# A new written-out step order for five instruction streams of a gated cross-attention kernel

## The chip, the cores and the metric

The kernel runs as one program on all 8 cores of one Trainium2 chip (trn2), each core on its own slice of the batch, with no exchange between them. The metric is the device time in microseconds of the slowest core. The time before is the median of 3 runs. A profiled execution is one more run of the same program; its trace gives the instructions of every engine: TensorE (PE), VectorE (DVE), ScalarE (ACT), GpSimd (POOL) and SyncE (SP), which here issues every DMA.

## The reference, cut to what matters

Two gated blocks run one after the other on x (32 x 64 x 512, of which a core has 4 x 64 tokens), with a context ctx of the same shape, all in float32:

```python
x = x + tanh(g_xattn[0]) * L0_xattn(layernorm(x), ctx, ctx)   # 16 heads, 4 "superposed" parts each, softmax attention
x = x + tanh(g_ffn[0])   * L0_ffn(layernorm(x))               # dense 512x512 plus LoRA, and a bias
x = x + tanh(g_xattn[1]) * L1_xattn(layernorm(x), ctx, ctx)   # 8 heads, softmax over features of q, over width of k
x = x + tanh(g_ffn[1])   * L1_ffn(layernorm(x))               # dense 512x512, plus the top-1 of 4 small experts
```

L1_xattn softmaxes its projected queries (steps ql, qs, qp below) and keys (kl), multiplies keys by values to a small context and that by the queries (y), and divides each result by its norm: `out / max(sqrt(sum(out*out)), 1e-12) * g * 8`. L1_ffn is `x @ W_up` plus `lora_B[e] (lora_A[e] x)` for the expert e with the highest gate logit.

## The kernel before, in words

A core's 256 tokens are 4 batches of 64, or 2 pairs of 128 (the partitions). Nothing in the program chooses the order at run time: `build` writes, for each engine, the steps that a list at the top of the file names. `TENSOR`, `VECTOR`, `SCALAR` and `GPSIMD` are the lists of the four compute engines and `LOADS` is the order in which SP issues the loads. The same name in two lists is one step in which first PE makes a result in PSUM and then another engine takes it. Each engine executes its list strictly in order; where a step needs something of another engine, it waits on a semaphore, and all that is behind it in its list waits too. PSUM is 3 wide regions and 2 narrow ones; `place_tiles` gives each step its region from the order of `TENSOR`, and a step waits until the region's last user has been read.

The steps that matter here, the digits being pair or batch and half:

- **kl, kt, kc** (PE, maximum on DVE, exponential on ACT): key logits of block 1, their transposes, the key context; **k, q, v, km, qm, vm**: projections of block 0; **kw, ch/cl**: splits of the k1 weight and of c into a high part (ACT) and a low part (POOL or DVE).
- **sm, mt, ss** (maximum `neg_max` L590 on DVE, its transpose on PE L1040, `max_t` L608 on DVE, the scores L1026 on PE, exponential L847 on ACT), **w, wt, at, o**: the attention of block 0; **ft, f**: its FFN. `o` and `f` end in a gated sum on DVE (L631) and the statistics of the next layernorm.
- **n** (DVE) and **i** (POOL): a layernorm's normalisation and its reciprocal root; `nXY` is norm X of pair Y. **b** (POOL): adds a bias to x. **bi, mx, id** (DVE): gated biases, mixing matrices, rounded identity. **lf**: LoRA folded into wf. **lu**: scales lora_B.
- **xh/xl**: x split into a high part (ACT L801) and a low part (DVE L637 for batches 0 and 2, POOL L423 for 1 and 3). **ql, qs, qp, qt**: query logits, shift and exponential, the product with the reciprocal denominators (POOL L479), the transposes (PE) and their copies into q_t (ACT L793).
- **qw** and **uw**: a weight (q1, wu) rounded on ACT, and its low part `wu_lo` = wu - wu_hi on POOL (L423); uw works on 128 x 2048 numbers.
- **y** (PE L1088, two ACT operations), **sq** (sum of squares on PE L1187, square root on ACT L909), **yn** (DVE: `rnorm` L663 to L665: maximum with a floor, reciprocal, spreading), **rt** (transposes back on PE, product and sum into x3 on DVE), **ut, z, u, zt, ux**: the last FFN; `z` ends in the expert's choice on DVE (L687 to L693), `ux` in the last sums (L782), which SP stores. **uh/ul**: high and low part of its input.
- **vx** (POOL L452, L455): zeroes the v_ext buffer and sets its ones. **th** (ACT L875): the gates' tanh.

The operation that the normalisation of y begins with has SBUF operands on both sides and a constant:

```python
own.link(nc.vector.tensor_scalar(rnorm[:, pair], rnorm[:, pair], NORM_FLOOR, None, ALU.max))
```

What y10 waits for is `g1` and the copies of `qt20`, `qt21`, `qt30` and `qt31`.

Of the kernel before, what the change touches and what calls it, by code (L numbers as in the profile page):

```python
# [48 lines left out]


TENSOR = """
kl00 kl01 kt00 kl10 kt01 kl11 kt10 kl20 kt11 k kl21 kt20 kc0 kl30 kl31 xt0 xt1 kt21 q1 kt31 q0 kt30 km kc1 qm v1 v0
sm00 sm01 vm0 mt00 ss00 sm10 vm1 mt01 sm11 mt10 ss01 ss10 mt11 w0 ss11 sm20 lf0 w1 mt20 wt0 sm21 wt1 sm30 lf1 at0 mt21
o0 ss20 ss21 mt30 sm31 ft0 w2 mt31 f0 ss30 ss31 w3 wt2 wt3 ql00 ql01 at1 qs00 o1 ql10 qs01 qt00 ft1 ql11 qs10 f1 qs11
vo qt01 g0 g1 qt10 ql20 qt11 ql21 qs20 ql30 qs21 ql31 y00 qs30 qt20 qs31 y01 qt21 sq0 qt30 qt31 rt0 y10 y11 ut0 sq1 z0
rt1 u0 zt0 ux00 ut1 ux01 z1 u1 zt1 ux10 ux11
""".split()
VECTOR = """
kw kl00 id sx1 kl01 kt00 kl10 n01 kl11 kl20 sx0 bi n00 kl21 mx k kl30 xt0 kl31 km qm sm00 mt00 sm01 sm10 mt01 mt10
sm11 mt11 sm20 w0 lf0 mt20 wt0 wt1 sm21 mt21 lf1 sm30 o0 n10 mt30 sm31 w2 mt31 f0 n20 xl0 wt2 wt3 ql00 ql01 qs00 o1  # L60
n11 ql10 qs01 ql11 qs10 f1 qs11 n21 g0 xl2 g1 ql20 ql21 qs20 ql30 ql31 qs21 qs30 qs31 yn0 rt0 n30 yn1 z0 rt1 n31 ux00
ux01 z1 ux10 ux11
""".split()
SCALAR = """
th ch0 kw ch1 kl00 kl01 ch2 kl10 kt01 kl11 kt10 ch3 kl20 kt11 kl21 kt20 kc0 xt1 kl30 kl31 q1 kt21 kt31 kt30 q0 km kc1
qm v1 v0 ss00 lu vm0 ss01 ss10 ss11 vm1 w1 at0 qw ss20 ss21 ft0 ss30 ss31 xh0 xh1 w3 at1 qs00 qs01 ft1 qt00 qs10 uw
qs11 vo qt01 xh2 xh3 qt10 qt11 qs20 qs21 y00 qs30 qs31 qt20 y01 qt21 sq0 qt30 qt31 y10 y11 ut0 sq1 uh0 zt0 ut1 uh1 zt1
""".split()
GPSIMD = """
cl0 cl1 i01 cl2 i00 b01 b00 cl3 vx qw b10 i10 i20 xl1 qp00 i11 b11 qp01 qp10 i21 qp11 xl3 qp20 qp21 qp30 qp31 uw i30  # L70
ul0 i31 ul1
""".split()
LOADS = """
c0 scalars k1 wo1 c1 x1 const gate c_t x0 wk part q1 biases la wq lora_up wv wo wv1 lb0 wf wu
""".split()
CONTINUES = {"qs": "ql", "ux": "u", "mt": "sm"}
IN_FIRST_BANK = ("sq", "z", "zt")
# [1217 lines left out]
```

How the kernel before makes its waits and increments, by code:

```python
    def link(self, instruction):  # L185
        self.step(instruction)
        self.engine.wait_ge(self.semaphore, self.done)
# [20 lines left out]
        def wait_full(engine, step):  # L209
            engine.wait_ge(full[REGION[tile_of(step)]], FILLED[step])
# [1 line left out]
        def wait_read(engine, tile):  # L213
            engine.wait_ge(free[REGION[tile]], TURN[tile] + 1)
# [141 lines left out]
        @block.sync  # L357
# [19 lines left out]
                    load(name, whole[name][:], t[name])  # L377
                if name in ("c0", "c1"):
                    load(name, c[:, int(name[1])], rows_of("c", int(name[1])))
                if name in ("x0", "x1"):
                    load(name, x[:, int(name[1])], rows_of("x", int(name[1])))
                if name == "scalars":
                    load(name, scalars[:], t[name].to_broadcast([P, SCALARS_W]))
                if name == "biases":
                    load(name, biases[:], t[name].to_broadcast([P, BIASES_W]))
                if name == "wo1":
                    sp.wait_ge(wo1_zeroed, 1)
                    for k in range(2):
                        sp.dma_start(wo1_t[columns(k, DH), :, columns(k, DH)], t["wo1"][columns(k, DH)]).then_inc(loaded["wo1"], 16)
            for step in steps("ux"):
                pair, side = (int(d) for d in number(step))
                if side == 0:
                    sp.wait_ge(half_out, nth(step) // 2 + 1)
                else:
                    wait_read(sp, tile_of(step))
# [14 lines left out]
            def all_done():  # L410
                pool.wait_ge(*last)
```

## Time and profile before

| what | value |
|---|---|
| median of 3 runs | 168.93 us (168.44 to 168.99) |
| the profiled execution | 169.12 us |
| its span on the slowest core, core 0 | 167.3 us |
| spans of the eight cores | 164.8 to 167.3 us |
| PE busy | 147.8 us, 88% |
| VectorE busy | 102.3 us, 61% |
| ScalarE busy | 79.8 us, 48% |
| POOL busy | 47.6 us, 28% |
| chain that ended last | PE 71%, VectorE 13%, ScalarE 6%, DMA 3% |

The span runs from the first to the last instruction of a core. The chain is followed back from the last instruction, each step to what released it. PEclk is the TensorE clock granted, as a share of 2.4 GHz; 0.5 is its lower level, 1.2 GHz. All times in the rows are microseconds from the span's start, unless marked ns.

### The profile page before, as it was taken

The numbers are of one execution on the slowest core, as the hardware profiler recorded it, in microseconds if no ns is written. First come the engines' busy times: TensorE is split into PE (matmuls) and PEld (weight loads), VectorE is DVE, ScalarE is ACT, GpSimd is POOL, SyncE is SP. The second block draws the span as 40 slices with busy tenths as digits, with TensorE's granted clock in tenths as the row PEclk, the third lists the DMA queues.
The fourth block names the chain that finished last, engine by engine and source line by source line (L and its number), as shares of the span: only waits on it lengthen the run. The fifth ranks groups of instructions, "written<-read, shape, count | busy, mean of one in ns | idle before, by whom it ended". The sixth has DMA issues, their size and how long they took to land.

```text
span 167.3 us, 3044 instructions; the slowest of 8 cores (164.8 to 167.3 us)
## 1 busy us (share of the span) xinstructions
PE 147.8 (88%) x1170; PEld 109.1 (65%) x1170; DVE 102.3 (61%) x171; ACT 79.8 (48%) x132; POOL 47.6 (28%) x54
## 2 busy tenths in 40 slices
PE   7369799999999999999799968999799980999993
PEld 6148588488856888868366655566576670569792
DVE  0186580960008997549887359598978919606622
ACT  3435970356499934561214171267834793042300
POOL 3523059200000000000205040368733698023320
PEclk9956999999999999999999999999999999579968
DMA  4799200999100000510000050000000000000001
GB/s 83 194 280 302 95 4 0 312 283 316 47 4 0 0 0 6 178 76 0 4 0 0 4 215 35 0 4 2 0 4 0 0 2 0 4 2 0 31 31 63
DMA packets 4206, 10.80 MB, mean 65 GB/s; under 512 B 1216, under 2 KB 1984, under 8 KB 3424
## 3 DMA queue, kind: packets, MB, share of 16 engines
q1 hardware_dynamic: 4192, 10.61, 20.7%
q8 instruction: 9, 0.15, 0.4%
q14 instruction: 5, 0.04, 0.1%
HBM read 10.08 MB, written 0.52 MB: 63 GB/s over the span
## 4 chain that ended last, share of the span: by engine, by line
PE 71%; DVE 13%; ACT 6%; issue 4%; DMA 3%; SPq 0%; POOL 0%; ACTq 0%; DVEq 0%
PE ps_narrow L947 8%; PE ps_narrow L933 8%; PE ps_wide L926 7%; PE ps_narrow L1088 6%; PE ps_narrow L983 4%; PE ps_wide L941 4%; PE ps_wide L1203 3%; PE ps_wide L1026 3%; DVE attn L622 3%; DMA k<-in_k_dram 3%; PE ps_wide L1070 2%; PE ps_narrow L1002 2%; DVE rnorm L663 2%; PE ps_narrow L926 2%; PE ps_wide L955 2%
## 5 line engine op out<-in xcount | busy, mean ns | idle before, releaser
L479 POOL TENSOR_TENSOR q_exp<-q_exp,q_rden 128x1024 f32<-128x1024 f32 x8 | 15.3, 1920 | 15.7 <-DVE q_rden L657 15.7
L818 ACT ACTIVATE ke<-ps_wide,neg_max_k 128x512 f32<-128x512 f32 x16 | 10.8, 687 | 12.2 <-DVE neg_max_k L568 12.2
L847 ACT ACTIVATE probs<-ps_wide 128x1024 f32<-128x1024 f32 x8 | 8.0, 1025 | 17.3 <-PE ps_wide L1033 17.3
L423 POOL TENSOR_TENSOR q_l<-q,q_h 128x512 fp32r<-128x512 f32 x1 | 1.3, 1271 | 52.0 <-issue 52.0
L568 DVE TENSOR_REDUCE neg_max_k<-ps_wide 128x2 f32<-128x1024 f32 x8 | 9.8, 1219 | 9.8 <-PE ps_wide L966 9.8
L560 DVE SCALAR_TENSOR_TENSOR kz_lo<-ps_wide,const,kz_hi 64x512 fp32r<-64x512 f32 x8 | 5.7, 747 | 12.7 <-ACT kz_hi L809 12.6
L926 PE MATMUL ps_wide<-const,ke 128*128 128x128 f32 x64 | 9.5, 298 | 2.4 <-ACT ke L818 2.4
L856 ACT ACTIVATE q_exp<-ps_wide 128x1024 f32<-128x1024 f32 x8 | 8.2, 1026 | 6.8 <-PE ps_wide L1070 6.8
L590 DVE TENSOR_REDUCE neg_max<-ps_wide 128x16 f32<-128x1024 f32 x8 | 9.8, 1220 | 2.6 <-PE ps_wide L1013 2.5
L926 PEld LDWEIGHTS ps_wide<-const,ke 128*128 128x128 f32 x64 | 8.3, 156 | 4.6 <-issue 2.2
L654 DVE TENSOR_REDUCE q_den<-q_exp 128x16 f32<-128x1024 f32 x8 | 9.7, 1209 | 1.2 <-ACT q_exp L856 1.2
L965 PE MATMUL ps_wide<-c_split,k_h 128*128 128x512 f32 x16 | 7.8, 485 | 2.6 <-DVE k_l L705 2.6
L1088 PE MATMUL ps_narrow<-q_t,g_t 128*64 128x256 f32 x64 | 10.1, 477 | 0.0
L648 DVE TENSOR_REDUCE q_max<-ps_wide 128x16 fp32r<-128x1024 f32 x8 | 9.5, 1203 | 1.0 <-PE ps_wide L1062 0.9
L793 ACT ACTIVATE q_t<-ps_wide 128x1024 f32<-128x1024 f32 x8 | 8.1, 1024 | 3.2 <-PE ps_wide L926 2.4
L926 PE MATMUL ps_wide<-const,q_exp 128*128 128x128 f32 x64 | 8.5, 276 | 1.0 <-POOL q_exp L479 0.9
L793 ACT ACTIVATE ke_t<-ps_wide 128x1024 f32<-128x1024 f32 x7 | 7.1, 1028 | 4.3 <-PE ps_wide L926 2.5
L663 DVE TENSOR_SCALAR rnorm<-rnorm 128x8 f32<-128x8 f32 x2 | 4.1, 2050 | 8.1 <-ACT rnorm L909 8.1
L926 PEld LDWEIGHTS ps_wide<-const,q_exp 128*128 128x128 f32 x64 | 7.0, 142 | 2.5 <-issue 2.3
L442 POOL TENSOR_TENSOR rstd<-mv,eps 128x1 f32<-128x1 f32 x8 | 1.7, 207 | 24.5 <-DVE mv L490 15.2
L1061 PE MATMUL ps_wide<-q_h,x_split 128*128 128x512 f32 x16 | 7.1, 445 | 1.5 <-issue 1.5
L1088 PEld LDWEIGHTS ps_narrow<-q_t,g_t 128*64 128x64 f32 x64 | 5.4, 173 | 4.3 <-issue 3.3
(156 smaller groups left out, 363.5 us busy)
## 6 DMA issues: line engine op xcount, KB each, us to landing
wk_t<-in_wk_dram SPq DMA_DIRECT2D x1, 1024.0 KB, 10.3
wq_t<-in_wq_dram SPq DMA_DIRECT2D x1, 1024.0 KB, 6.2
wv_t<-in_wv_dram SPq DMA_DIRECT2D x1, 1024.0 KB, 8.8
wo_t<-in_wo_dram SPq DMA_DIRECT2D x1, 1024.0 KB, 11.4
wf_t<-in_wf_dram SPq DMA_DIRECT2D x1, 1024.0 KB, 4.8
wu_t<-in_wu_dram SPq DMA_DIRECT2D x1, 1024.0 KB, 4.7
biases<-in_biases_dram SPq DMA_DIRECT2D x1, 514.0 KB, 10.2
c<-in_c_dram SPq DMA_DIRECT2D x2, 256.0 KB, 4.1
```

The lines of the kernel that those rows point to most:

```text
L479: signal(nc.gpsimd.tensor_tensor(*queries_and_denominators(buffer), ALU.mult), q_prob_ready[buffer])
L568: nc.vector.tensor_reduce(neg_max_k[:, b, 2 * u:2 * u + 2], region(step)[:], AX.X, ALU.max, negate=True).then_inc(kmax_ready, 1)
L590: own.link(nc.vector.tensor_reduce(neg_max[:, b, u], region(step)[:].rearrange("p a (x k) -> p (a x) k", k=S), AX.X, ALU.max, negate=True))
L648: nc.vector.tensor_reduce(q_max[:, buffer], region(step)[:].rearrange("p n (h d) -> p (n h) d", d=DH), AX.X, ALU.max, negate=True).then_in ...
L654: own.link(nc.vector.tensor_reduce(q_den[:, buffer], by_head(q_exp[buffer][:]), AX.X, ALU.add))
L793: empty(step, nc.scalar.activation(dst, src, ACT.Copy))
L818: exp = nc.scalar.activation(ke[:, u, jj], region(step)[:, jj], ACT.Exp, bias=neg_max_k[:, b, 2 * u + jj:2 * u + jj + 1], accum_out=den_k[ ...
L856: empty(tile_of(step), nc.scalar.activation(q_exp[buffer][:], flat(region(tile_of(step))[:]), ACT.Exp))
L926: mm = nc.tensor.transpose(tile[:, columns(j)], src(j), ident)
L933: mm = nc.tensor.matmul(tile[:, columns(n, TOK)], w[:, k, columns(2 * int(number(step)) + n)], rhs[:, k, :], start=k == 0, stop=k == KC - 1)
L947: mm = nc.tensor.matmul(tile, lhs[:, k, :], rhs[:, k, :], start=k == 0, stop=k == KC - 1)
L1088: mm = nc.tensor.matmul(tile[columns(b, S), 0:D // 2], g_t[:, pair, b, j, :], q_t[:, b, j, columns(side, D // 2)], start=j == 0, stop=j == ...
```

## The change

The five lists are written anew. Every list has the same steps as before, on the same engines, and no function is touched, so each instruction is the same and only its place in its engine's order differs; a few steps get another PSUM region. The moves by list:

- **TENSOR**: kc0 ahead of kt20; kl30 behind kl31, xt0 and xt1; w0 ahead of mt11; mt20 ahead of w1; ft0 and w2 ahead of sm31, and mt31 behind f0; qt30 ahead of sq0.
- **VECTOR**: kl01 ahead of sx1; mx and id behind kl11; bi and sx0 ahead of n01; k, kl31, xt0, kl30 in that order; mt20 ahead of lf0; lf1 ahead of mt21; z1 ahead of ux01.
- **SCALAR**: th behind ch2 in the middle of the kl steps; kt11, kl20, kc0, kl21, kt20 in that order; kt21, kl31, q1, kl30; lu ahead of v0; qw behind ss01; vm1 ahead of ss11; xh3 ahead of xh2; sq1 ahead of ut0.
- **GPSIMD**: vx first; b00 ahead of b01; i10 ahead of qw; b11 ahead of i11; uw ahead of qp20 instead of behind qp31.
- **LOADS**: const, c1, x1, wk, c_t, gate, x0, biases, part and q1 in that order; wv and wo1 ahead of la, lb0 and wv1 ahead of wf, wo behind wf.

```diff
--- before.py
+++ after.py
@@ -49,29 +49,29 @@
 
 
 TENSOR = """
-kl00 kl01 kt00 kl10 kt01 kl11 kt10 kl20 kt11 k kl21 kt20 kc0 kl30 kl31 xt0 xt1 kt21 q1 kt31 q0 kt30 km kc1 qm v1 v0
-sm00 sm01 vm0 mt00 ss00 sm10 vm1 mt01 sm11 mt10 ss01 ss10 mt11 w0 ss11 sm20 lf0 w1 mt20 wt0 sm21 wt1 sm30 lf1 at0 mt21
-o0 ss20 ss21 mt30 sm31 ft0 w2 mt31 f0 ss30 ss31 w3 wt2 wt3 ql00 ql01 at1 qs00 o1 ql10 qs01 qt00 ft1 ql11 qs10 f1 qs11
-vo qt01 g0 g1 qt10 ql20 qt11 ql21 qs20 ql30 qs21 ql31 y00 qs30 qt20 qs31 y01 qt21 sq0 qt30 qt31 rt0 y10 y11 ut0 sq1 z0
+kl00 kl01 kt00 kl10 kt01 kl11 kt10 kl20 kt11 k kl21 kc0 kt20 kl31 xt0 xt1 kl30 kt21 q1 kt31 q0 kt30 km kc1 qm v1 v0
+sm00 sm01 vm0 mt00 ss00 sm10 vm1 mt01 sm11 mt10 ss01 ss10 w0 mt11 ss11 sm20 lf0 mt20 w1 wt0 sm21 wt1 sm30 lf1 at0 mt21
+o0 ss20 ss21 mt30 ft0 w2 sm31 f0 mt31 ss30 ss31 w3 wt2 wt3 ql00 ql01 at1 qs00 o1 ql10 qs01 qt00 ft1 ql11 qs10 f1 qs11
+vo qt01 g0 g1 qt10 ql20 qt11 ql21 qs20 ql30 qs21 ql31 y00 qs30 qt20 qs31 y01 qt21 qt30 sq0 qt31 rt0 y10 y11 ut0 sq1 z0
 rt1 u0 zt0 ux00 ut1 ux01 z1 u1 zt1 ux10 ux11
 """.split()
 VECTOR = """
-kw kl00 id sx1 kl01 kt00 kl10 n01 kl11 kl20 sx0 bi n00 kl21 mx k kl30 xt0 kl31 km qm sm00 mt00 sm01 sm10 mt01 mt10
-sm11 mt11 sm20 w0 lf0 mt20 wt0 wt1 sm21 mt21 lf1 sm30 o0 n10 mt30 sm31 w2 mt31 f0 n20 xl0 wt2 wt3 ql00 ql01 qs00 o1
+kw kl00 kl01 sx1 kt00 kl10 kl11 mx id kl20 bi sx0 n01 n00 kl21 k kl31 xt0 kl30 km qm sm00 mt00 sm01 sm10 mt01 mt10
+sm11 mt11 sm20 w0 mt20 lf0 wt0 wt1 sm21 lf1 mt21 sm30 o0 n10 mt30 sm31 w2 mt31 f0 n20 xl0 wt2 wt3 ql00 ql01 qs00 o1
 n11 ql10 qs01 ql11 qs10 f1 qs11 n21 g0 xl2 g1 ql20 ql21 qs20 ql30 ql31 qs21 qs30 qs31 yn0 rt0 n30 yn1 z0 rt1 n31 ux00
-ux01 z1 ux10 ux11
+z1 ux01 ux10 ux11
 """.split()
 SCALAR = """
-th ch0 kw ch1 kl00 kl01 ch2 kl10 kt01 kl11 kt10 ch3 kl20 kt11 kl21 kt20 kc0 xt1 kl30 kl31 q1 kt21 kt31 kt30 q0 km kc1
-qm v1 v0 ss00 lu vm0 ss01 ss10 ss11 vm1 w1 at0 qw ss20 ss21 ft0 ss30 ss31 xh0 xh1 w3 at1 qs00 qs01 ft1 qt00 qs10 uw
-qs11 vo qt01 xh2 xh3 qt10 qt11 qs20 qs21 y00 qs30 qs31 qt20 y01 qt21 sq0 qt30 qt31 y10 y11 ut0 sq1 uh0 zt0 ut1 uh1 zt1
+ch0 kw ch1 kl00 ch2 th kl01 kl10 kt01 kl11 kt10 ch3 kt11 kl20 kc0 kl21 kt20 xt1 kt21 kl31 q1 kl30 kt31 kt30 q0 km kc1
+qm v1 lu v0 ss00 vm0 ss01 qw ss10 vm1 ss11 w1 at0 ss20 ss21 ft0 ss30 ss31 xh0 xh1 w3 at1 qs00 qs01 ft1 qt00 qs10 uw
+qs11 vo qt01 xh3 xh2 qt10 qt11 qs20 qs21 y00 qs30 qs31 qt20 y01 qt21 sq0 qt30 qt31 y10 y11 sq1 ut0 uh0 zt0 ut1 uh1 zt1
 """.split()
 GPSIMD = """
-cl0 cl1 i01 cl2 i00 b01 b00 cl3 vx qw b10 i10 i20 xl1 qp00 i11 b11 qp01 qp10 i21 qp11 xl3 qp20 qp21 qp30 qp31 uw i30
+vx cl0 cl1 i01 cl2 i00 b00 b01 cl3 i10 qw b10 i20 xl1 qp00 b11 i11 qp01 qp10 i21 qp11 xl3 uw qp20 qp21 qp30 qp31 i30
 ul0 i31 ul1
 """.split()
 LOADS = """
-c0 scalars k1 wo1 c1 x1 const gate c_t x0 wk part q1 biases la wq lora_up wv wo wv1 lb0 wf wu
+c0 scalars k1 const c1 x1 wk c_t gate x0 biases part q1 wv wo1 la wq lora_up lb0 wv1 wf wo wu
 """.split()
 CONTINUES = {"qs": "ql", "ux": "u", "mt": "sm"}
 IN_FIRST_BANK = ("sq", "z", "zt")
```

## Rows read from the trace of the kernel before

**Rows 1.** The cores view: span and mean granted TensorE clock.

```profile
core 0: 167.3 us, clock 0.944
...
core 4: 167.2 us, clock 0.979
```

**Rows 2.** Windows of core 0: busy us (instructions) by engine, then PEclk, DMA share, GB/s.

```profile
21.40:61.40 40.00, 40.00 (x205) 30.59 (x203) 20.78 (x31) 24.90 (x49) 7.46 (x8) 1.00 0.33 101
...
104.40:120.20 15.80, 15.65 (x131) 10.31 (x129) 13.20 (x22) 9.74 (x11) 9.83 (x10) 1.00 0.01 2
...
133.00:138.50 5.50, 4.52 (x38) 3.46 (x32) 2.01 (x3) 4.90 (x7) 5.50 (x4) 1.00 0.00 1
...
142.50:150.00 7.50, 7.47 (x39) 4.39 (x40) 2.88 (x7) 1.07 (x3) 0.93 (x3) 0.59 0.01 3
...
159.00:162.70 3.70, 3.70 (x21) 3.70 (x21) 1.01 (x5) 0.04 (x1) 0.82 (x1) 0.56 0.11 35
```

**Rows 3.** Chain of waits, core 0: start us, us, what.

```profile
1.64 4.33 DMA k<-in_k_dram
...
21.41 6.94 PE ps_wide L941 x32
...
120.27 1.46 issue
...
131.56 1.90 PE ps_narrow L1088 x16
...
137.76 3.94 DVE rnorm L663
...
142.53 1.08 PE ps_narrow L926 x4
...
143.62 6.13 PE ps_narrow L1088 x32
```

**Rows 4.** Timeline of core 0, VectorE: start us, us, what, idle before.

```profile
23.45 1.48 DVE L502 TENSOR_SCALAR xn<-x,mv,rstd 128x512 f32<-128x512 f32 x1 [0.27 <-POOL rstd L443]
...
91.20 0.41 DVE L608 TENSOR_TENSOR max_t<-ps_wide,const 128x256 fp32r<-128x256 f32 x1
...
94.58 0.75 DVE L631 SCALAR_TENSOR_TENSOR x<-ps_narrow,gate_r,x 128x512 f32<-128x512 f32 x1 [2.96 <-PE ps_narrow L947]
...
120.19 1.44 DVE L637 TENSOR_TENSOR x_split<-xn,x_split 64x512 fp32r<-64x512 f32 x1
...
137.76 3.93 DVE L663 TENSOR_SCALAR rnorm<-rnorm 128x8 f32<-128x8 f32 x1 [3.46 <-ACT rnorm L909]
...
151.34 0.17 DVE L663 TENSOR_SCALAR rnorm<-rnorm 128x8 f32<-128x8 f32 x1 [4.61 <-ACT rnorm L909]
```

**Rows 5.** Timeline of core 0, POOL, same columns.

```profile
23.38 1.26 POOL L463 TENSOR_TENSOR x<-x,biases 128x512 f32<-128x512 f32 x1
...
119.03 2.05 POOL L479 TENSOR_TENSOR q_exp<-q_exp,q_rden 128x1024 f32<-128x1024 f32 x1 [0.62 <-DVE q_rden L657]
...
121.23 1.55 POOL L423 TENSOR_TENSOR x_split<-xn,x_split 64x512 fp32r<-64x512 f32 x1
...
128.02 1.90 POOL L479 TENSOR_TENSOR q_exp<-q_exp,q_rden 128x1024 f32<-128x1024 f32 x1 [5.24 <-DVE q_rden L657]
...
131.57 5.62 POOL L479 TENSOR_TENSOR q_exp<-q_exp,q_rden 128x1024 f32<-128x1024 f32 x3 [1.65 <-DVE q_rden L657]
...
137.15 4.50 POOL L423 TENSOR_TENSOR wu_lo<-wu_t,wu_hi 128x2048 fp32r<-128x2048 f32 x1
```

**Rows 6.** Chain of waits, core 4.

```profile
145.22 5.91 PE ps_narrow L1088 x32
```

**Rows 7.** Timeline of core 0, ScalarE.

```profile
137.62 1.98 ACT L793 ACTIVATE q_t<-ps_wide 128x1024 f32<-128x1024 f32 x2
...
151.13 0.18 ACT L909 ACTIVATE rnorm<-ps_wide 128x8 f32<-128x8 f32 x1
```

**Rows 8.** Timeline of core 0, PE.

```profile
151.24 1.05 PE L1195 MATMUL ps_wide<-gate_t,xn_t 128*128 128x36 f32 x8
```

## The prediction, made before the change was built

> **What bounds the kernel now.** I read the cores view first: the eight cores end between 164.8 and 167.3 us, core 0 at 167.3 and core 4 at 167.2 [rows 1], so a change has to shorten several cores. The profiled execution took 169.12 us, 1.82 more than its span of 167.3; the median of the runs is 168.93, so this execution stands 0.19 above it.
>
> Next the chain of waits. It is TensorE for 71% of the span, and the windows view shows why: from 21.4 to 61.4 us PE is busy 40.00 of 40.00 us, and from 104.4 to 120.2 us 15.65 of 15.80 [rows 2]. Where PE is full, a new order of the same matmuls buys nothing. It can buy where the chain leaves PE: at the head (the k1 load lands after 4.33 us, then softmax maxima up to 21.41), between 76 and 104 us (VectorE), for 1.46 us at 120.27, and once in a striking way at 137.76: VectorE's `rnorm` L663 holds the chain 3.94 us, PE resumes at 142.53, and y10 and y11 take 6.13 us [rows 3].
>
> L663 is a tensor-scalar on 128x8 numbers. The VectorE timeline has it twice: 3.93 us at 137.76 and 0.17 us at 151.34 [rows 4]. Nothing in the operation makes 3.76 us. The POOL timeline has `wu_lo` from 137.15 for 4.50 us, until 141.65 [rows 5]; L663 ends at 141.69. All eight cores show 3.92 to 3.93 us for it. The first normalisation is a second case: n00 (L502, tensor-scalar, SBUF in and out) at 23.45 takes 1.48 us [rows 4] beside POOL's bias addition, 23.38 to 24.64 [rows 5], where n01, with POOL idle, takes 0.54. So the trace says that such an operation waits for POOL's running one to end.
>
> The second loss follows. PE does nothing from 138.4 to 142.5; in the window 142.5 to 150 the granted clock is 0.59, against 1.00 from 133 to 138.5 [rows 2]: most of y10 and y11 runs at 1.2 GHz instead of 2.4. The 32 matmuls take 6.13 us on core 0 [rows 3] and 5.91 on core 4 [rows 6]; y01's 16, at the full clock, take 1.90 [rows 3] and y00's 1.88, so 32 should take 3.8.
>
> **The change part by part.**
>
> *`uw` ahead of qp20.* POOL finishes xl3 at 122.78 (121.23 + 1.55) and starts qp20 at 128.02, because VectorE's denominators are not there earlier [rows 5]. The gap is 5.24 us, `wu_lo` takes 4.50: it ends at 127.28, 0.74 before qp20 is due. ScalarE has `wu_hi` ready at 115.5. In the gap VectorE runs only reductions and reciprocals; reductions beside POOL's q_exp products took their usual 1.2 us and the products their usual 1.90. So the move costs nothing; without the 0.74 us of cover, each us that `wu_lo` is late makes qp20, qt20 and all behind them a us late.
>
> *L663 afterwards.* POOL's last product still ends at 137.19, so L663 starts at 137.76 and takes 0.17. Reciprocal (0.20) and spread (0.43) follow, rt0 starts on PE at 138.75 and ends at 139.35. What is late next is ScalarE: y10 needs all four q_t copies, and the pair of copies from 137.62 takes 1.98, to 139.60 [rows 7]. y10 starts at 139.65 instead of 143.62: **-3.97**. PE's gap shrinks from 4.1 us to two of about 0.35, so I expect the full clock: 3.76 for y10 and y11 instead of 5.91 on core 4: **-2.15** (core 0: -2.37).
>
> *qt30 before sq0 on PE.* qt30 waits for POOL's product, 135.32, as it did; sq0 (0.9 us) then ends at 137.25 instead of 135.6. ScalarE's square root starts at 137.55 anyway, since its table load ends at 137.53. Zero; cover 0.3 us.
>
> *sq1 before ut0 on ScalarE.* The square root for pair 1 has to wait for PE's sq1, which waits for y_sq. Before, the ut0 copy (0.60) ran in that wait, the square root came at 151.13 [rows 7] and z0 on PE at 151.24 [rows 8], rt1 at 152.36. Now the copy comes behind the square root: z0 about 0.65 late, and it ends 0.4 after rt1's old start; u0 and all behind queue on PE: **+0.4** (bounds: 0 and 0.65).
>
> *z1 before ux01 on VectorE.* z1 was never held by ux01. Now ux01 (0.45 us) follows z1's route, whose last step ends 2.41 after z1's start; ux01 ends at 2.9, and zt1, in the same PSUM region, would have started at 2.8: **+0.2** (bounds 0 and 0.45). ux01's store is 3 us later and still ends ahead of the last one.
>
> *sm31 and f0 before mt31 on PE.* f0 no longer waits for VectorE's sm31 maximum (0.16) nor for mt31 (0.30), and ends about 0.35 earlier, 94.2. But VectorE's list keeps mt31 ahead of f0: max_t (0.41 at 91.20 [rows 4]) now waits for PE's mt31 behind f0, at 94.5, and x2 at 94.58 [rows 4] moves to about 95.0. Behind x2 stand the statistics, n20, xl0, the attention divisions and the query maximum, which is on the chain to 103.7: **+0.4** (bounds: -0.35, if VectorE had slack, and +0.7). The swaps w0/mt11, mt20/w1 and lf0/mt20 exchange operations that wait for nothing there: w0's first half needs only ss00, the second half starts after ss01's exponential. Zero.
>
> *xh3 before xh2.* ql20 waits for xl2, on VectorE at 120.19 for 1.44 us [rows 4], which ends when POOL's product of 119.03 to 121.08 [rows 5] is over. xh2 is now ready at 120.65 instead of 120.0, still before 121.08: zero, upper bound 1.3 (below).
>
> *The head.* v_ext's zeroing (2.03 + 0.71 us) goes to POOL's front. POOL is free from 1.83, so it ends at 4.6, and cl0 started at 4.86. kl01's maximum comes 1.2 us earlier, but kt00 and kl10 on PE (11.55 to 15.24) go by kl00's exponential, and they set k's start at 21.41. Loads: c_t, wk, part and x0 land by about 18 in the new order, by summed bytes at the old rate; wf is issued at 67.84 and lands in 4.8, wo behind it by about 77, and o0 needs it at 82.5. If ScalarE needed a second table load (1.28 us) for `th`, it falls in its 2.68 us of idleness before kl00. From k to sm00 PE is full and stays so: I followed kl21, kc0, kt20, kl31, xt0, xt1, kl30 and their copies and found each in time, the closest kt21 (0.5 us), behind kt20's copy at 35.9. Zero, bounds -0.3 and +0.5.
>
> **The sum.** Core 4: 167.2 - 3.97 - 2.15 + 0.4 + 0.4 + 0.2 = 162.1. Core 0: 167.3 - 3.97 - 2.37 + 1.0 = 161.95. The others come out lower. Plus 1.82 outside the span: 163.9; taken against the median, which is 0.19 lower, 163.7. I say **163.8 us**. With the three small additions at their bounds together (-0.35 to +1.8 against +1.0) this case reaches from 162.5 to 164.6.
>
> The Trainium skill, page "SBUF — State Buffer", section "Who interferes with whom", puts the mechanism so: VectorE's second port pair is GpSimd's only one, the pair is an exclusive lock, and whichever starts first holds it for its whole instruction. It counts a VectorE operation with two SBUF inputs as a contender too, against a GpSimd operation that reads SBUF. L663's row agrees. By that page xl2 is a risk of this change, since it has two SBUF inputs: rival C prices it from rows.
>
> **Rivals.**
>
> A. *The clock does not come back.* y10 follows transposes, a square-sum of 2-column matmuls and two short gaps; if the clock falls in them, y10 and y11 still take 5.9: 163.8 + 2.15 = 165.95. For it: the work there is light. Against: from 133 to 138.5 the same work kept 1.00 [rows 2], and on every core it fell only in or behind the 4.1 us in which PE did nothing. 12%.
>
> B. *A fall in the tail on a late core.* Cores 0 and 3 ran u1 at about half clock: core 0's window 159 to 162.7 has 0.56 [rows 2], 3.50 us against 1.98 on the others. If it hits one of the late cores, +1.5: 165.3. 15%.
>
> C. *POOL takes the pair first.* xl2 now asks at 120.65, 0.43 before POOL is free for xl3. If xl3 (1.26 us alone) goes first, ql20 is 1.3 late, on the chain: 165.1. 6%.
>
> D. *Slower: the k1 load.* The 1 MB of wk is now issued at about 3.5 us instead of 6.4, behind c1 and x1. If the queue shares its engines among transfers in flight instead of serving them in order, k1 lands later than its 5.97 [rows 3], and the whole chain with it. It outweighs the 5.1 us gained from a landing at 11.1 on; at 11.7 it would give 169.5. Against: in the load burst at 28.4 us, transfers landed in order of issue. 3%.
>
> E. *The change does not do what it says.* If L663's 3.76 us are not POOL's doing but the square root's result arriving late, nothing is gained and 1.0 is lost: 169.9. Against: the ends agree to 0.04 us in all eight cores. 2%.
>
> **How the numbers follow.** The forecast's own case has 60%, A 12, B 15, C 6, D 3, E 2; the remaining 2 is for losses of under 1 us more than my bounds at the head. The range goes from 162.6 to 166.0, which takes in A, B and C and leaves out D, E and the edge. About 0.3% (0.5 us) is what a measurement here can tell from no change. All cases but D and E are faster by more: faster 0.94, same 0.02 (D with k1 near 11), slower 0.04.
>
> **What would show it.** In the profile after: `wu_lo` on POOL from 122.8 to 127.3, and qp20 not later than 128.0 plus the shift of its stage; L663 at 0.17 both times; y10 about 1.9 us behind L663's start; y10 and y11 in 3.8 us at clock 1.00; z0 0.65 later behind y11's end than the present 1.6; x2 0.4 later; k's start within 0.5 of 21.4. I am wrong if y10 and y11 stay at 5.9 (A), if k1 lands late (D), if L663 is still long (E), or if qp20 waits for `wu_lo`.

## The result, and the profile after

The kernel after takes **164.54 us** in the median of 4 runs (163.34 to 164.95) against 168.96 (168.44 to 169.09, 4 runs) of the kernel before: ratio 0.9732 [0.9678, 0.9787]. The profiled execution took 164.49 us, 1.99 more than the span of its slowest core, core 5. The forecast was 163.8 with a range of 162.6 to 166.0.

The cores view after:

```profile
core 0: 160.7 us, clock 0.997
...
core 4: 161.0 us, clock 1.000
core 5: 162.5 us, clock 0.979
```

Core 4 lost 6.2 us of its span against [rows 1], and its mean clock rose from 0.979 to 1.000. Core 5 stands 1.5 above it, at a lower clock; where it loses this is told below.

A core's span contains a head that differs from core to core and from run to run: k begins on PE at 20.5 to 22.9 us in the profile before and at 20.6 to 22.1 after. I therefore compare one stretch that leaves it out, from k's first matmul on PE to the end of the last sum on VectorE. Before, it takes 142.07 to 142.22 us on cores 1, 2, 4, 5 and 6 (0 and 3 lose more in the tail, 143.9 and 143.8; 7 loses less behind the stall, 140.8). After, it takes 136.65 to 136.69 on cores 0, 2, 3, 4, 6 and 7. That is 5.44 less on core 4 (142.13 to 136.69), where the forecast said 5.12. On the chip of the first set of experiments below, cores 0 to 3 lose 2.0 to 4.4 us between k and o0 in the profile of every kernel, so those are read on cores 4 to 7.

VectorE's timeline of core 4 after (start us, us, what, idle before):

```profile
95.21 0.42 DVE L608 TENSOR_TENSOR max_t<-ps_wide,const 128x256 fp32r<-128x256 f32 x1 [1.54 <-PE ps_wide L1040]
95.55 0.74 DVE L631 SCALAR_TENSOR_TENSOR x<-ps_narrow,gate_r,x 128x512 f32<-128x512 f32 x1
...
121.60 0.96 DVE L637 TENSOR_TENSOR x_split<-xn,x_split 64x512 fp32r<-64x512 f32 x1 [0.51 <-ACT x_split L801]
...
138.63 0.17 DVE L663 TENSOR_SCALAR rnorm<-rnorm 128x8 f32<-128x8 f32 x1 [3.45 <-ACT rnorm L909]
```

L663 takes 0.17 us the first time too, on all eight cores, instead of 3.93 [rows 4]. POOL's timeline of core 4 shows why nothing stands in its way:

```profile
119.96 2.05 POOL L479 TENSOR_TENSOR q_exp<-q_exp,q_rden 128x1024 f32<-128x1024 f32 x1 [0.61 <-DVE q_rden L657]
122.16 1.55 POOL L423 TENSOR_TENSOR x_split<-xn,x_split 64x512 fp32r<-64x512 f32 x1
123.79 4.58 POOL L423 TENSOR_TENSOR wu_lo<-wu_t,wu_hi 128x2048 fp32r<-128x2048 f32 x1
128.89 1.90 POOL L479 TENSOR_TENSOR q_exp<-q_exp,q_rden 128x1024 f32<-128x1024 f32 x1 [0.52 <-DVE q_rden L657]
132.50 5.62 POOL L479 TENSOR_TENSOR q_exp<-q_exp,q_rden 128x1024 f32<-128x1024 f32 x3 [1.71 <-DVE q_rden L657]
```

`wu_lo` now fills the gap that was 5.24 us idle in [rows 5], and qp20 still waits 0.52 for VectorE's denominators, not for POOL. The last product ends at 138.12, half a microsecond before L663 is asked.

Next the chain of waits on core 5 (start us, us, what), around the old stall:

```profile
1.64 4.23 DMA k<-in_k_dram
...
20.74 6.94 PE ps_wide L941 x32
...
119.68 1.46 issue
...
130.91 1.90 PE ps_narrow L1088 x16
...
134.67 0.92 ACT q_t L793
135.60 1.20 ACT L909
...
137.99 1.03 ACT q_t L793
139.16 3.67 PE ps_narrow L1088 x32
```

The VectorE piece of 3.94 us in [rows 3] is gone. In its place stand ScalarE's q_t copy, the table load for the square root, and the second q_t copy: this is what the forecast named as late next. y10 and y11 take 3.67 instead of 6.13 and 5.91 [rows 3, 6]. The loads at the head did no harm (k1 landed 4.23 after its start, 4.33 before), and the 1.46 us of PE before ql20 are still there.

ScalarE and PE on core 4 in the tail, ScalarE first:

```profile
138.50 2.04 ACT L793 ACTIVATE q_t<-ps_wide 128x1024 f32<-128x1024 f32 x2
...
145.77 0.18 ACT L909 ACTIVATE rnorm<-ps_wide 128x8 f32<-128x8 f32 x1 [0.54 <-PE ps_wide L1187]
145.84 0.59 ACT L793 ACTIVATE xn_t<-ps_narrow 128x512 f32<-128x512 f32 x1
```

```profile
140.68 3.67 PE L1088 MATMUL ps_narrow<-q_t,g_t 128*64 128x256 f32 x32 [0.40 <-ACT q_t L793]
...
146.58 1.05 PE L1195 MATMUL ps_wide<-gate_t,xn_t 128*128 128x36 f32 x8 [0.85 <-ACT xn_t L793]
```

The square root now stands ahead of the ut0 copy ([rows 7] has the copy in the wait ahead of it), ScalarE waits 0.54 for PE, and PE then waits 0.85 for the copy: z0 [rows 8] is the step that pays.

Last, the windows of core 5, the slowest after (busy us and instructions by engine, then granted clock, DMA share, GB/s):

```profile
138.00:143.00 5.00, 4.47 (x38) 3.30 (x39) 2.88 (x7) 1.98 (x4) 0.91 (x3) 1.00 0.02 5
143.00:150.00 7.00, 6.15 (x44) 6.10 (x43) 4.24 (x14) 2.23 (x6) 1.30 (x2) 0.79 0.00 0
150.00:160.00 10.00, 9.57 (x52) 7.96 (x51) 2.92 (x11) 1.53 (x4) 2.20 (x4) 0.81 0.08 26
```

Where [rows 2] had 0.59 from 142.5 to 150, the clock is 1.00 through y10 and y11. But on core 5 it falls behind them, part of the time to half, and u0 takes 2.95 us and u1 3.41 where core 4 has 1.92 and 1.99. The stretch from k to the last sum is 139.68 there, 3.0 more than elsewhere. Core 1 loses 1.6 once (138.27), over z0, rt1 and u0: z0's eight matmuls take 1.57 instead of 1.05. This is rival B of the prediction, on cores that had started early (k at 20.57 on both).

### The profile page after: what moved, and what is told of

Same layout as the page of the kernel before. It is cut to its first block, busy times and chain, and to the rows that moved or that the text cites. A ratio compares the mean times of both kernels' runs of the same rounds, so it can differ in the third digit from the quotient of the medians.

```text
span 162.5 us, 3043 instructions; the slowest of 8 cores (159.6 to 162.5 us)
## 1 busy us (share of the span) xinstructions
PE 144.9 (89%) x1170; PEld 108.5 (67%) x1170; DVE 96.7 (60%) x171; ACT 79.9 (49%) x132; POOL 47.5 (29%) x54
## 4 chain that ended last, share of the span: by engine, by line
PE 71%; DVE 12%; ACT 7%; issue 4%; DMA 3%; SPq 0%; POOL 0%; ACTq 0%; DVEq 0%
PE ps_narrow L933 9%; PE ps_narrow L947 8%; PE ps_wide L926 7%; PE ps_narrow L1088 5%; PE ps_narrow L983 4%; PE ps_wide L941 4%; PE ps_wide L1203 4%; PE ps_wide L1026 3%; DVE attn L622 3%; DMA k<-in_k_dram 3%; PE ps_wide L1070 2%; PE ps_narrow L1002 2%; PE ps_narrow L926 2%; ACT ke L818 2%; PE ps_wide L955 2%
## 5 line engine op out<-in xcount | busy, mean ns | idle before, releaser
L926 PE MATMUL ps_wide<-const,ke 128*128 128x128 f32 x64 | 8.5, 275 | 2.8 <-ACT ke L818 2.8
L926 PEld LDWEIGHTS ps_wide<-const,ke 128*128 128x128 f32 x64 | 7.1, 140 | 5.6 <-issue 2.7
L1088 PE MATMUL ps_narrow<-q_t,g_t 128*64 128x256 f32 x64 | 7.6, 383 | 0.4 <-ACT q_t L793 0.4
L983 PE MATMUL ps_narrow<-ke_t,c_t 128*64 128x512 f32 x32 | 7.3, 599 | 0.0
L947 PE MATMUL ps_narrow<-wo_t,attn_t 128*128 128x512 f32 x16 | 7.3, 596 | 0.0
L933 PE MATMUL ps_narrow<-xn_t,wq_t 128*128 128x256 f32 x32 | 7.2, 379 | 0.0
```

The source lines that it names most:

```text
L926: mm = nc.tensor.transpose(tile[:, columns(j)], src(j), ident)
L933: mm = nc.tensor.matmul(tile[:, columns(n, TOK)], w[:, k, columns(2 * int(number(step)) + n)], rhs[:, k, :], start=k == 0, stop=k == KC - 1)
L947: mm = nc.tensor.matmul(tile, lhs[:, k, :], rhs[:, k, :], start=k == 0, stop=k == KC - 1)
L983: mm = nc.tensor.matmul(tile[columns(b, S)], c_t[:, n, columns(2 * pair + b, S)], ke_t[:, b, n, :], start=n == 0, stop=n == KC - 1)
L1088: mm = nc.tensor.matmul(tile[columns(b, S), 0:D // 2], g_t[:, pair, b, j, :], q_t[:, b, j, columns(side, D // 2)], start=j == 0, stop=j == ...
```

## The experiments

Each table gives the median device time with its lowest and highest, and then the stretch from k's first matmul to the last sum on the cores without a clock fall in the tail, which repeats to about 0.05 us within most kernels. Each set ran on another chip, so each table has the kernel before as measured there.

### First set: the move alone, all but the move, the clock alone, the form of the instruction

The stretch and the stages in this table are of cores 4 to 7. The uw move alone on the kernel before:

```diff
 GPSIMD:
-... xl3 qp20 qp21 qp30 qp31 uw i30
+... xl3 uw qp20 qp21 qp30 qp31 i30
```

> The kernel before with one step moved: uw on POOL ahead of qp20 instead of behind qp31; every other list as before. Theory P (POOL's wu_lo holds VectorE's L663, and the idle 4 us take TensorE's clock down): L663 takes 0.17 us, y10 starts 3.9 us earlier behind L663's start, y10 and y11 take 3.7 instead of 5.9, and the time falls by 5.5 to 6.5 us, to 162.5 to 163.5, that is 1 us or so below the new order, whose other moves cost 0.4 to 1.0 by the prediction. Rival S (the 3.76 us are a late square root, and the gain comes from the other moves): 168.9, no change. Rival T (the other moves carry 1 us or more of the gain): 164.5 to 166.

The new order with uw back in its old place:

```diff
 GPSIMD of the kernel after:
-... xl3 uw qp20 qp21 qp30 qp31 i30
+... xl3 qp20 qp21 qp30 qp31 uw i30
```

> The new order with uw alone put back behind qp31. Theory P: L663 takes 3.9 us again, y10 and y11 5.9, and the time is 169.0 to 169.9, since the other moves save nothing and cost up to 1.0. Rival S: 164.5 as with the whole change. Rival T: 166 to 168, the other moves being worth a part of the gain.

The kernel before, with PE kept at work while L663 waits:

```diff
                 if k == "rt":
+                    for _ in range(9 if pair == 0 else 0):
+                        nc.tensor.matmul(tile[:, 0:TOK], z_sel[:, 0], flat(z_sel[:]), start=True, stop=True)
```

> The kernel before with nine matmuls of zeros (128x128 by 256 columns each, 0.43 us at the full clock) ahead of rt0's transposes, written to rt0's own region and overwritten there; wu_lo and L663 stay as they are. It leaves L663's wait and takes only TensorE's idleness away. If the idle gap costs the clock: y10 and y11 take 3.7 us instead of 5.9 and rt0 0.6 instead of 1.08, L663 still takes 3.9, and the time falls by 2.3 to 2.9, to 166.1 to 166.7. If the low clock there has another cause: y10 and y11 stay at 5.9 and the time at 168.9.

The kernel before, order untouched, with other instruction forms for the normalisation of y:

```diff
-own.link(nc.vector.tensor_scalar(rnorm[:, pair], rnorm[:, pair], NORM_FLOOR, None, ALU.max))
 own.link(nc.vector.reciprocal(rnorm[:, pair], rnorm[:, pair]))
-nc.vector.tensor_copy(by_head(y_sq[:, pair]), rnorm[:, pair].unsqueeze(2).to_broadcast([P, 2 * KC, DH])
+nc.vector.tensor_reduce(by_head(y_sq[:, pair]),
+    rnorm[:, pair].unsqueeze(2).unsqueeze(3).to_broadcast([P, 2 * KC, DH, 1]), AX.X, ALU.max)
```

> The kernel before, its order untouched, wu_lo still behind qp31; only the form of yn's operations is changed: the maximum with the floor 1e-12 is left out (no norm here comes near it), and the spreading of the 8 numbers over 512 columns is a maximum over one element (tensor-reduce) instead of a copy. If what waits is VectorE's form of instruction (tensor-scalar and copy with SBUF operands) and not VectorE as such: reciprocal and spread run beside wu_lo within 1 us, y10 starts 3.9 us earlier, and the time is 162.5 to 163.5. If any SBUF work of VectorE waits for POOL, or if the square root's result is late: the reciprocal or the reduction lasts until wu_lo's end, 168.9.

| kernel | device us | k to last sum | L663, first | y10 and y11 |
|---|---|---|---|---|
| before, on this chip | 170.72 (170.00 to 171.56, one 237.96) | | | |
| uw alone | 166.31 (166.01 to 167.51) | 136.06 to 136.13 (cores 4, 6, 7) | 0.17 | 3.67 |
| new order, uw back | 171.93 (171.09 to 172.63) | 142.36, 142.64, 143.03 (cores 4 to 6) | 3.92 | 5.58, 5.82, 6.25 |
| PE gap filled | 170.63 (169.89 to 171.55) | 139.36 to 139.39 (cores 4 to 6) | 3.94 | 3.67 |
| reduce form | 166.07 (164.42 to 167.16) | 136.12 to 136.15 | left out | 3.67 |

Three things follow. **The uw move carries all of the gain and more.** With it alone, core 4 has 136.06, 6.07 less than before; the device time is 4.4 less (166.31 against 170.72), under the 5.5 to 6.5 expected, and is set by cores 0 to 3. With everything but it, the kernel is no faster than before (171.93 against 170.72). The other moves together cost 0.63 on core 4 (136.69 against 136.06).

**POOL's operation is the cause.** In the kernel with uw put back, L663 is long again and ends 0.03 us behind `wu_lo` (136.73 + 4.51 = 141.24). POOL's and VectorE's rows on core 4:

```profile
136.73 4.51 POOL L422 TENSOR_TENSOR wu_lo<-wu_t,wu_hi 128x2048 fp32r<-128x2048 f32 x1
```

```profile
137.34 3.93 DVE L662 TENSOR_SCALAR rnorm<-rnorm 128x8 f32<-128x8 f32 x1 [3.46 <-ACT rnorm L908]
```

**It is the form of VectorE's instruction that waits**, not VectorE or its data. In the reduce form POOL still runs `wu_lo` at the old place, and VectorE makes the normalisation beside it. POOL's and then VectorE's rows of core 4:

```profile
136.90 4.53 POOL L423 TENSOR_TENSOR wu_lo<-wu_t,wu_hi 128x2048 fp32r<-128x2048 f32 x1
```

```profile
137.51 0.20 DVE L663 RECIPROCAL rnorm<-rnorm 128x8 f32<-128x8 f32 x1 [3.46 <-ACT rnorm L908]
137.74 0.69 DVE L664 TENSOR_REDUCE attn_t<-rnorm 128x512 f32<-128x512 f32 x1
...
140.09 1.89 DVE L675 SCALAR_TENSOR_TENSOR x<-attn,x 128x512 f32<-128x512 f32 x1
```

The reciprocal and the reduction are not held. The next operation with two SBUF inputs, L675, is: it takes 1.89 instead of 0.69 and ends at 141.98, 0.55 behind `wu_lo` (141.43). There it costs nothing, as nothing on the chain waits for it. The Trainium skill, page "SBUF — State Buffer", section "Who interferes with whom", counts both held forms among the contenders, L663's tensor-scalar (in its modes that use both port pairs) and L675's two SBUF inputs, and the trace agrees with it on each: 3.92 and 1.89 us. This version leaves the floor out and needs no new order; its stretch is 136.12 to 136.15 and its time 166.07 us, where the uw move alone has 136.06 to 136.13 and 166.31: the same gain by another way.

The filled gap splits the 6 us: with L663 at 3.94 as before but PE at work, 142.1 becomes 139.4, so **2.7 us are the clock** (2.3 in y10 and y11, 0.4 in the transposes ahead of them) and the remaining **3.3 are the stall itself**. The device time (170.63, where 166.1 to 166.7 was expected) does not show it, since cores 0 to 3 set it. The third set has the same kernel on another chip.

### Second set: the small terms, and the tail

The kernel after once more:

> The new order unchanged, once more, as the measure for the runs beside it: 0.973 of before. From k's first matmul to the last sum on VectorE 136.7 us on a core whose TensorE keeps the full clock.

The kernel after with one pair of steps back on ScalarE:

```diff
 SCALAR:
-... y10 y11 sq1 ut0 uh0 ...
+... y10 y11 ut0 sq1 uh0 ...
```

> The new order with ut0 put back ahead of sq1 on ScalarE. If the swap cost what the prediction said: y11's end to u0's start falls from 3.5 to 3.05 us, and from k's start to the last sum 136.7 falls to 136.25. If the square root for pair 1 was what the tail waited for: no change or 0.1 us more.

Three of the small moves back, that one and two on VectorE:

```diff
 SCALAR:
+... y10 y11 ut0 sq1 uh0 ...
 VECTOR:
-... mt31 f0 n20 ...      -... ux00 z1 ux01 ...
+... f0 mt31 n20 ...      +... ux00 ux01 z1 ...
```

> The new order with three swaps undone: ut0 ahead of sq1 (ScalarE), f0 ahead of mt31 and ux01 ahead of z1 (VectorE). Theory P, that these carry what the new order loses against uw alone (136.7 against 136.1 from k's start to the last sum): 136.0 to 136.2, and 0.5 us off the time, 0.970 of before. Rival: the loss sits elsewhere, in PE's order or in xh3 and xh2, and 136.5 or more remains.

That version with more work on PE in the tail:

```diff
+                if k == "sq" and pair == 1:     # and the same line ahead of z0
+                    nc.tensor.matmul(tile[:, 0:TOK], z_sel[:, 1], flat(z_sel[:]), start=True, stop=True)
+                if k == "z" and pair == 1:
+                    for _ in range(2):
+                        nc.tensor.matmul(tile[:, 0:P], <g_t, its first 128 columns, twice>, start=True, stop=True)
```

> The same with short matmuls of no use added on TensorE where the tail waits: 256 columns ahead of sq1 and of z0, twice 128 ahead of z1, each overwritten. They add up to 0.5 us to 136.1 where the clock holds. If they keep the clock from falling on single cores behind y11 (u0 2.5 to 2.95 us instead of 1.9, u1 3.4 instead of 2.0), the slowest core gains 1 to 2 us and the time is 0.962 to 0.966 of before; if the fall has nothing to do with the light work there, cores still fall and the time is 0.3 to 0.5 us above the three swaps undone.

| kernel | device us | ratio | k to last sum |
|---|---|---|---|
| before, on this chip | 170.32 (168.97 to 170.63, and 174.06, 174.32, 185.61) | | |
| after, again | 165.87 (163.85 to 169.2) | 0.9752 [0.9694, 0.9811] | 136.61 to 136.69; core 3 138.19 |
| ut0 first | 164.43 (one run) | | 136.17 to 136.21; core 4 137.62 |
| three back | 165.28 (164.13 to 165.56, one 179.33) | 0.9713 [0.9665, 0.9761] | 136.12 to 136.19; cores 0 to 3 137.6 to 137.7 |
| filled tail | 165.14 (163.22 to 167.11) | 0.969 [0.9627, 0.9754] | 136.86; cores 2 to 7 138.8 to 139.1 |

ScalarE's swap costs 0.47 of the 0.63: from the end of y11 to u0 it is 3.50 with it and 3.03 without. z1 ahead of ux01 is worth about 0.05 more (from u0 to the last sum 10.92 with it, 10.88 without). The intervals of the device times are too wide to rank these versions; the stretches rank them.

The filled tail is **inconclusive**. No core fell to half clock in it, but six cores show another level in the tail, 0.81, and the same level stands in the version without the fill, on cores 0 to 3. A window of core 4 with the fill:

```profile
150.00:160.00 10.00, 10.00 (x64) 8.65 (x63) 4.41 (x14) 1.76 (x4) 2.20 (x4) 0.81 0.08 26
```

The fill itself costs 0.7 on the cores at full clock (136.86 against 136.15), about what it would have to win on average.

### Third set: pieces of wu_lo, the filled gap again, two more orders

The kernel before, with `wu_lo` made by four operations of 128x512 (PE waits for all four):

```diff
-signal(rest_of(flat(wu_lo[:]), flat(wu_t[:]), flat(wu_hi[:])), wu_lo_ready)
+for part4 in range(4):
+    signal(rest_of(wu_lo[:, part4], wu_t[:, part4], wu_hi[:, part4]), wu_lo_ready)
```

> The kernel before, uw still behind qp31, but wu_lo as four POOL operations of 128x512 (1.27 us each) instead of one of 128x2048. If VectorE waits only for the POOL operation that is running when it asks, and then goes ahead of the next one: L663 ends with the first piece, after 0.6 to 0.7 us instead of 3.9, the spreading copy L665 waits for the end of the second, rt0 starts at about 140.4 instead of 142.5, the clock mostly holds, and from k's start to the last sum it is 137 to 138 us instead of 142.1: 0.972 to 0.978 of before. If POOL keeps the port as long as it has work: 142.1 and 1.00.

The filled gap, the same kernel as in the first set, on this chip:

> The filled gap once more (nine matmuls of zeros ahead of rt0, wu_lo and L663 as before), since the cores of one die were disturbed beside it: from k's start to the last sum 139.4 us instead of 142.1 on a core at the full clock, and the time 0.984 of before. If the fill buys the clock and pays it back elsewhere: 1.00.

The kernel after with f0 ahead of mt31 on VectorE, nothing else:

```diff
-... w2 mt31 f0 n20 ...
+... w2 f0 mt31 n20 ...
```

> The new order with f0 ahead of mt31 on VectorE. If x2's wait for mt31 was on the chain as the prediction put it (0.4 us): from o0's to o1's first matmul 21.7 instead of 22.1, and 136.3 instead of 136.7 from k's start to the last sum. If VectorE is late there anyway: 136.6 to 136.7; with f0 and two others put back, o0 to o1 stayed at 22.1.

The version with three moves back, and xl3 ahead of qp11 on POOL:

```diff
-... i21 qp11 xl3 uw qp20 ...
+... i21 xl3 qp11 uw qp20 ...
```

> The new order with the three swaps undone, and on POOL xl3 ahead of qp11. VectorE's xl2, with two SBUF inputs, then meets an idle POOL. If it was POOL's product that made it 1.0 to 1.4 us long: xl2 takes 0.69 and ql20 starts 0.25 us earlier, but qp11 comes 2 us late and qt11 with it, so that from k's start to the last sum it is 137 to 137.5 instead of 136.1. If xl2's length has another cause: it stays above 0.9.

| kernel | device us | ratio | k to last sum |
|---|---|---|---|
| before, on this chip | 169.57 (168.66 to 170.53) | | |
| wu_lo in four | 163.30, 165.62, 166.82, and one 475.24 | 0.9708 [0.9586, 0.983] | none: the profile is of the 475 us |
| gap filled, again | 167.16 (166.95 to 168.39) | 0.9888 [0.9811, 0.9965] | 139.35 to 139.40, all eight cores |
| f0 first | 163.79 (one run) | | 136.63 to 136.70 |
| xl3 first | 165.66 (one run) | | 137.26 (cores 1 and 6); the others 138.2 to 138.9 |

**The clock by itself.** Here the filled gap is faster in device time too, though it only adds work: 167.16 against 169.57, ratio 0.9888 with its interval below 1. That is less than the 0.984 expected; the stretch is 2.7 shorter on all eight cores, as expected. Its rows of core 4, PE (the trace lists each of the nine added matmuls twice):

```profile
137.89 4.05 PE L1190 MATMUL ps_narrow<-z_sel 128*128 128x256 f32 x18
142.12 0.66 PE L926 MATMUL ps_narrow<-const,attn_t 128*128 128x128 f32 x4 [0.18 <-DVE attn_t L665]
142.71 3.67 PE L1088 MATMUL ps_narrow<-q_t,g_t 128*64 128x256 f32 x32
```

L663 is as long as ever (3.95 from 137.42), y10 starts 5.29 us behind it, and yet y10 and y11 take 3.67, and the transposes ahead of them 0.66 instead of 1.08 [rows 3].

**wu_lo in four** gives the device time of a kernel without the stall in three runs of four. The profiled execution was the fourth, of 475 us, in which POOL had finished `wu_lo` before L663 was asked (299.49 and 299.80 on core 4). Whether L663 waits for the running piece alone is thus borne out by the time only, and by no row.

**f0 first on VectorE is worth nothing** (136.63 to 136.70 against 136.65 to 136.69). Between o0 and o1 it takes 22.1 us as the kernel after does, against 21.95 before. Its rows of core 4, whose k starts at 20.83:

```profile
93.78 0.75 DVE L628 SCALAR_TENSOR_TENSOR x<-ps_narrow,gate_r,x 128x512 f32<-128x512 f32 x1 [1.38 <-PE ps_narrow L944]
...
95.41 0.42 DVE L605 TENSOR_TENSOR max_t<-ps_wide,const 128x256 fp32r<-128x256 f32 x1
```

x2 starts 72.95 behind k's first matmul, where the kernel after has 73.45 (95.55 less 22.10) and the kernel before 73.32. So in the kernel after x2 does wait for max_t. But now max_t ends at 75.00 instead of 73.53 behind k, the second scores on PE and their exponential on ScalarE come later, and x's split xh0, behind them in ScalarE's list, starts at 76.61 against 76.65: the 0.5 us won at x2 is lost there.

**xl3 first missed.** I had expected xl2 to meet a POOL that had nothing to do and to take 0.69. POOL's rows of core 4, and then VectorE's:

```profile
120.25 1.26 POOL L417 TENSOR_TENSOR x_split<-xn,x_split 64x512 fp32r<-64x512 f32 x1 [1.65 <-ACT x_split L795]
121.58 2.23 POOL L473 TENSOR_TENSOR q_exp<-q_exp,q_rden 128x1024 f32<-128x1024 f32 x1
```

```profile
120.86 1.20 DVE L631 TENSOR_TENSOR x_split<-xn,x_split 64x512 fp32r<-64x512 f32 x1 [0.51 <-ACT x_split L795]
```

xl2 is asked at 120.86, in the middle of xl3, waits until 121.51 and ends at 122.06. In its turn qp11 takes 2.23 instead of 1.90. The wait has only changed its owner. On cores 1 and 6 the stretch is 1.1 longer than in the version it was made from, within the 137 to 137.5 expected for the late qp11. The other six lose 0.9 to 1.6 more by the clock: PE waits 1.70 us ahead of ql20 and 0.66 ahead of qt11 there, and behind these waits the granted clock is 0.57 on core 4, where core 1, with a wait of 1.70 and one of 0.64, keeps 1.00 (windows of core 4, then of core 1):

```profile
124.00:128.00 4.00, 4.00 (x15) 3.50 (x16) 1.24 (x2) 1.02 (x1) 4.00 (x1) 0.57 0.00 0
```

```profile
124.00:128.00 4.00, 3.93 (x21) 3.11 (x22) 2.20 (x3) 2.05 (x2) 4.00 (x1) 1.00 0.00 0
```

## Why the prediction was right, point by point

The bound and the mechanism held; of the five terms three were right, two small ones were off in size, and a rival came in on top.

- **y10's start, -3.97: right.** From o1 to y10 it is 35.43 on core 4, 39.27 before: -3.84. L663 is at 0.17, `wu_lo` ran from 123.79 to 128.37, 0.52 before qp20, and ScalarE's q_t copies are late next.
- **The clock, -2.15: right.** 5.91 became 3.67 on core 4 and 6.13 became 3.67 on core 0. Core 7 is an exception that the prediction did not name: behind the same gap its 32 matmuls had taken only 4.6, so it had less to win. The filled gap showed the term apart from the stall. So rival A fell.
- **sq1 before ut0, +0.4: right.** +0.48 between y11 and u0; put back, it gives 0.47.
- **mt31 behind f0, +0.4: mis-sized.** The step was right in kind: f0 on PE ends 0.37 earlier than before, and x2, behind max_t in VectorE's list, still starts 0.13 later (73.45 against 73.32 behind k's first matmul, core 4); with the two turned round on VectorE x2 starts 0.5 earlier. It was too large in size: the sum had max_t start at 94.5 on core 0, which is 73.26 behind k's first matmul there (21.24), and it starts at 73.11; and x2 starts 0.08 ahead of max_t's end, not behind it. So o1 starts 0.12 later and not 0.4 (o0 to o1 grew from 21.95 to 22.12 because o0 also starts 0.04 earlier). And it is PE's order, mt31 behind f0, that costs this: VectorE's order turned round does not win it back.
- **z1 before ux01, +0.2: mis-sized.** From u0 on it is 0.06 more (10.93 against 10.87), and putting it back gave about 0.05.
- **xh3 before xh2, zero: right**, and rival C fell: VectorE's xl2 goes first and ends at 122.56, and POOL's xl3 takes 1.55 beside it instead of 1.26. That xl2 takes 0.96 instead of 1.44 buys nothing: it is asked later by as much.
- **The head, zero: right.** k's start has a mean of 21.4 over the five profiles with the old head and 21.3 over the eight with the new one, with single cores between 19.9 and 23.0 in both. Rival D fell.
- **Rival E fell**: the kernel with uw put back has the stall at its old length.
- **Rival B came**, twice as dear as priced (+3.0 on core 5, as both u0 and u1 were slow), but on an early core. (What speaks against A in the prediction, that the clock fell only around the 4.1 us gap, leaves out the tail, where B itself has cores 0 and 3 at half clock.)

By its sum core 4 would end at 162.1; it ended at 161.0, of which 0.76 is an earlier start of k and 0.3 the two small terms. The slowest core was 5, by the clock. So that the total of 164.5 lies so near to the forecast is in part luck: in the profiled execution two deviations nearly cancel, and in the run of 164.59 us the slowest core took only 161.2, with 3.4 us outside the spans instead of 2.0, which nothing here explains. The sum's own case is better seen in a run such as 163.34 (slowest core 161.3). The other moves of the change cost 0.6 us; the best version measured by the stretch is the kernel before with the uw move alone.

**What stays open**: what makes a core's clock fall in the tail, in roughly one core of eight, and whether filling PE's short waits there would stop it; the wait for a single piece of a split operation, in rows; why core 7 lost less behind the same gap; and where the start of k gets its spread of 3 us.

## What to carry to other kernels

When a tiny operation of VectorE takes microseconds, look at what POOL runs at the moment it ends: a long POOL operation on SBUF held VectorE's tensor-scalars on SBUF (L663, n00) and its operations with two SBUF inputs (L675, xl2), but not its reductions and reciprocals, so move the long one into a gap of POOL's, or change VectorE's form. Count a hole in PE twice, once for itself and once for the slower clock behind it (3.3 and 2.7 us here). And judge edits of half a microsecond on a stretch between two fixed events, not on the span, when the cores' starts spread by 3 us.

## What the runs showed of the hardware that was not expected

- **A clock level between the two.** In the version with three moves back, cores 0 to 3 ran at a granted 0.81 from 144 us to the end without a break; u0's sixteen matmuls took 2.24 us to the next step where a core at 1.00 took 1.99, so 1.12 times as long and not the 1.23 that 0.81 would make. Core 0:

```profile
144.00:160.00 16.00, 14.22 (x89) 12.18 (x88) 7.67 (x24) 3.19 (x8) 3.66 (x5) 0.81 0.09 31
```

  The record is neither of the two levels, and it came to the cores of a die (0 to 3 here) together. It also stands, between k and o0, on cores 0 to 3 of all four kernels of the first set, where PE is full: with the uw move alone, core 0 has 0.81 from 28 to 46 us and core 4 has 1.00. That is where those cores fall behind. Core 0 of the uw move alone:

```profile
28.00:46.00 18.00, 18.00 (x85) 12.99 (x84) 6.94 (x8) 7.34 (x18) 3.41 (x4) 0.81 0.81 221
```

- **An execution of 475 us** of a kernel that otherwise takes 165: k's 32 matmuls took 26.25 us on core 0 and 19.05 on core 4 instead of 6.94, while POOL's products took their usual 1.90. The cores view says 1.00 for every core:

```profile
core 0: 473.5 us, clock 1.000
...
core 4: 348.0 us, clock 1.000
```

  But the trace of this execution holds no clock record at all, on any core, where every other profile here has at least two on each: the 1.00 stands for records that are missing, and what clock TensorE was granted is not known. Read a 1.00 in the cores view together with the duration of a known group of matmuls.
- **POOL pays too.** Beside VectorE's operations its 1.90 us product took 2.05 and 2.23 and its 1.26 us difference 1.55. Its 128x512 difference took 1.44 instead of 1.27 where it started while VectorE's copy L665 ran (core 4 of the kernel before); beside the reduction that stands in that place in the reduce form it took 1.27. Whether a running POOL operation holds such a copy, no row here shows.
